# The selective scan's 384 tiles as one stream, with the side work between tiles

## The edit

1. Each engine has one loop over all images, `for g, j in scan_turns()`: g counts directions from -4 to 33, j the 12 tiles of each, and t = 12 g + j is the tile where 0 <= t < 384. In every turn an engine does its part of tile t and then the side work listed for this place: of the next direction (`due`), of the next image (`new`) and of the image before (`old`). A turn with t below 0 or above 383 has side work alone.
2. PE passes all side products through the one PSUM slot `m.s1`; `claim` waits until the product before it in the list `front_units` has been taken out. The fold, the spread and the skip term keep their places.
3. Softplus is one ACT instruction (`ACT.Softplus`) straight from PSUM, followed by a preload of the set with exp and ln. The steps on DVE (L1427 to L1442) are gone.
4. The convolution: nine taps as scaled copies on ACT, eight adds on POOL. The product dt*u, the normalising product of the output norm and all gates move from DVE to POOL; the square and the affine step move to ACT, as does the copy of y.
5. `dt`, `du`, `pad`, `ca`, `y0`, `y1` get tiles of their own, `zs` two, and x a third buffer. Three images are loaded at the start, then one for each image stored.
6. `store_dt` is issued by SP in turn 8 of the direction before; `load_tile` waits for its landing in turns 0 and 1 only. Even tiles are loaded from SP's queue, odd ones from ACT's, three tiles ahead of the decay.

The diff, cut to its core (the loops and waits that the prediction speaks of; signals and declarations are left out):

```diff
-def load_tile(eng, m, b, i):
-
-    k, j = divmod(i, NG)
-    rows = m.dtd[k % 2, DB * ORDER[j]:DB * (ORDER[j] + 1), :].rearrange("(d o) n -> d o n", o=1)
-    eng.dma_start(m.dts[i % DTS][:], rows.broadcast_to([DB, NS, N])).then_inc(m.s["B"].dt_in[i % DTS], 16)
+ADDS = {(1, 4): 1, (1, 6): 2, (1, 8): 3, (1, 10): 4, (2, 0): 5, (2, 2): 6, (2, 5): 7, (2, 7): 8}
+def load_tile(eng, m, t):
+
+    s = m.s["B"]
+    g, j = divmod(t, NG)
+    if j < 2:
+        eng.wait_ge(s.dt_out, 16 * (g + 1))
+    if t >= DTS:
+        eng.wait_ge(s.h, t - DTS + 1)
+    rows = m.dtd[g % 2, DB * ORDER[j]:DB * (ORDER[j] + 1), :].rearrange("(d o) n -> d o n", o=1)
+    eng.dma_start(m.dts[t % DTS][:], rows.broadcast_to([DB, NS, N])).then_inc(s.dt_in[t % DTS], 16)
 # PE
+    for g, j in scan_turns():
+        at, t, due, new, old = scan_place(g, j)
+        if 0 <= t + 2 < ALL_TILES:
+            spread_du(t + 2)
+        if j == 1 and due is not None:
+            project("dt", due, m.wdt, CP, s.dtp_ps)
+        if at == (0, 2) and new is not None:
+            claim(("sums", new))
+            norm_tensor(nc, pe, m, m.s1[0:CP, 0, 0:2 * NC], turns("B", new))
+        if at == (1, 2) and old is not None:
+            pe.wait_ge(s.yz, old + 1)
+            outer("out0", old, 0)
+        if j == 3 and due is not None:
+            project("b", due, m.xbw, P, s.brep_ps)
+        if at == (0, 4) and old is not None:
+            pe.wait_ge(s.ysb, NHF * (old + 1))
+            average("mean", old, s.mean_ps)
+        if at == (1, 4) and old is not None:
+            outer("out1", old, 1)
+        if j == 5 and due is not None:
+            project("c", due, m.xcw, P, s.crep_ps)
+        if at == (0, 7) and old is not None:
+            pe.wait_ge(s.sq, old + 1)
+            average("var", old, s.var_ps)
+        if at == (0, 9) and new is not None:
+            inner("xh", new, 0, s.xh_ps)
+        if at == (0, 11) and new is not None:
+            inner("z", new, 1, s.z_ps)
+        if t % TILES == 3 and 0 <= t < ALL_TILES:
+            skip(t // TILES)
+        if 4 <= t <= ALL_TILES + 2 and t % BANDS == 1:
+            fold(t // BANDS - 1, 0)
+        if 4 <= t <= ALL_TILES + 2 and t % BANDS == 2:
+            fold(t // BANDS - 1, 1)
 # ACT
+    def softplus(due):
+
+        act.wait_ge(s.dtp_ps, due + 1)
+        if due:
+            act.wait_ge(s.dt_out, 16 * due)
+            act.wait_ge(s.scaled, due)
+        nc.scalar.activation(m.dt[:], s1[0:CP, :], ACT.Softplus, bias=m.dtb[:, due % KD:due % KD + 1]) \
+            .then_inc(s.soft, 1)
+        nc.scalar.preload_act_table_set("natural_log_exp_and_others")
+    for g, j in scan_turns():
+        at, t, due, new, old = scan_place(g, j)
+        if t == 0:
+            load_tile(nc.scalar, m, 1)
+        if 0 <= t < ALL_TILES:
+            decay(t)
+        if t % 2 == 0 and 0 <= t and t + 3 < ALL_TILES:
+            load_tile(nc.scalar, m, t + 3)
+        if j == 3 and due is not None:
+            softplus(due)
+        if at == (0, 3) and old is not None:
+            summed(old, 0)
+        if at == (0, 4) and old is not None:
+            summed(old, 1)
+        if j == 5 and due is not None:
+            copy_b(due)
+        if at == (0, 5) and new is not None:
+            norm_scalar(nc, act, m, turns("B", new))
+        if j == 7 and due is not None:
+            copy_c(due)
+        if at == (0, 7) and old is not None:
+            squared(old)
+        if j == 8 and due is not None:
+            high_du(due)
+        if at == (0, 9) and old is not None:
+            inverse(old)
+        if at == (0, 11) and new is not None:
+            inner(new)
+        if at == (1, 1) and old is not None:
+            affine(old)
+        if at == (1, 2) and new is not None:
+            raw_z(new)
+        if at == (1, 3) and new is not None:
+            tap(new, 0, old)
+        if at in ADDS and new is not None:
+            tap(new, ADDS[at], old)
+        if at == (2, 9) and new is not None:
+            gates(new)
 # DVE
+    for g, j in scan_turns():
+        at, t, due, new, old = scan_place(g, j)
+        if 0 <= t < ALL_TILES:
+            input_term(t)
+            states(t)
...
+        if at == (0, 5) and old is not None:
+            centered(old)
...
+        if j == 9 and due is not None:
+            low_du(due)
+        if at == (1, 3) and old is not None:
+            residual(old, 0)
+        if at == (1, 5) and old is not None:
+            residual(old, 1)
 # POOL
+        if 0 <= t < ALL_TILES:
+            readout(t)
+        if j == 4 and due is not None:
+            scaled(due)
+        if at == (0, 9) and old is not None:
+            normal(old)
+        if at == (1, 0) and old is not None:
+            gated(old)
+        if at in ADDS and new is not None:
+            add(new, ADDS[at])
+        if at == (2, 9) and new is not None:
+            gate_u(new)
+        if at == (2, 11) and new is not None:
+            gate_z(new)
 # SP
+    for g, j in scan_turns():
+        at, t, due, new, old = scan_place(g, j)
+        if j == 8 and due is not None:
+            store_dt(due)
+        if 0 <= t < ALL_TILES and t % 2 == 0:
+            load_tile(sp, m, t)
+        if at == (1, 10) and old is not None:
+            store(old)
+        if at == (2, 0) and new is not None and 3 <= new + 1 < B:
+            load(new + 1)
```

More of the change, by code:

```diff
@@ new lines, in scan_tensor, with claim, project, inner @@
+def scan_tensor(nc, pe, m):
+    s = m.s["B"]
+    begin(pe, m, "B")
+    units = front_units()
+    before = {unit: units[i - 1] for i, unit in enumerate(units) if i}
+    def claim(unit):
+        kind, of = before.get(unit, (None, 0))
+        if kind == "dt":
+            pe.wait_ge(s.soft, of + 1)
+        if kind == "b":
+            pe.wait_ge(s.brep, of + 1)
+        if kind == "c":
+            pe.wait_ge(s.crep, of + 1)
+        if kind == "sums":
+            pe.wait_ge(m.i.sums_used, turns("B", of) + 1)
+        if kind == "mean":
+            pe.wait_ge(s.cen, of + 1)
+        if kind == "var":
+            pe.wait_ge(s.var_ln, of + 1)
+        if kind == "xh":
+            pe.wait_ge(s.xh, of + 1)
+        if kind == "z":
+            pe.wait_ge(s.z_raw, of + 1)
+        if kind == "out0":
+            pe.wait_ge(m.i.x_done, NC * turns("B", of) + 1)
+        if kind == "out1":
+            pe.wait_ge(m.i.x_done, NC * turns("B", of) + 2)
+    def project(kind, due, wt, rows, ready):
+        claim((kind, due))
+        k = due % KD
+        if kind == "dt" and k == 0:
+            pe.wait_ge(s.u, due // KD + 1)
+        for f in range(NHF):
+            last = nc.tensor.matmul(m.s1[0:rows, f, :], wt[:, k, :], steps_of(m.u[:], k, f, f + 1),
+                                    start=True, stop=True)
+        last.then_inc(ready, 1)
+    def inner(kind, new, o, ready):
+        claim((kind, new))
+        pe.wait_ge(m.i.xn, NC * (turns("B", new) + 1))
@@ L1210, in project, with average @@
[L1210 to L1223 removed]
+        last.then_inc(ready, 1)
+    def average(kind, old, ready):
+        claim((kind, old))
+        for f in range(NHF):
+            last = nc.tensor.matmul(m.s1[0:CP, f, :], m.mean[:], m.y0[:, f * HF:(f + 1) * HF], start=True, stop=True)
+        last.then_inc(ready, 1)
@@ new lines, in outer, with skip @@
+    def outer(kind, old, c):
+        claim((kind, old))
+        for f in range(NHF):
+            last = nc.tensor.matmul(m.s1[0:CP, f, :], m.outw[:, c * CP:(c + 1) * CP], m.y0[:, f * HF:(f + 1) * HF],
+                                    start=True, stop=True)
+        last.then_inc(s.out_ps, 1)
+    def skip(b):
+        pe.wait_ge(s.u, b + 1)
+        if b:
+            pe.wait_ge(s.ysb, NHF * b)
+        for f in range(NHF):
+            nc.tensor.matmul(m.px[0:CP, f, :], m.diag[:], m.u[:, f * HF:(f + 1) * HF],
+                             start=True, stop=False, skip_group_check=True)
@@ L1228, in spread_du, with fold @@
         last.then_inc(s.du_ps, 1)
[L1230 to L1234 removed]
+    def fold(group, f):
+        pe.wait_ge(s.hc, BANDS * (group + 1))
+        for t in range(BANDS * group, BANDS * (group + 1)):
+            g, j = divmod(t, NG)
+            k = g % KD
             v, band = divmod(j, BANDS)
```

538 lines of the change are left out of this document (241 added, 297 removed).

## What the kernel has to compute

```
xh, z = split(x @ in_proj_w.T)
xc = silu(depthwise_conv3x3(xh) + conv_b)
xs = xc in four orders: rows, columns, and both reversed
dts, Bs, Cs = split(x_proj_w[k] @ xs[k])           # 12, 16, 16 rows, k = 0..3
dt = softplus(dt_projs_w[k] @ dts + dt_projs_b[k])
for t in range(L):                                 # state h: 96 channels x 16
    h = h * exp(dt[t] * A) + (dt[t] * u[t]) * B[t]
    y[t] = sum_n(h * C[t]) + D * u[t]
y = sum of the four directions, each back in the order of rows
y = layer_norm(y) * g + b
out = (y * silu(z)) @ out_proj_w.T
```

## Baseline

| what | value |
|---|---|
| median of 3 runs | 8041.63 us (8033.96 to 8047.45) |
| span of the profiled execution | 8047.3 us, inside the range of the runs; no time beside the span is given for it |
| busy share of the span | PE 81%, DVE 66%, ACT 41%, POOL 16% |
| layer B, from the first statistics to the last residual | 1785 to 4346 us |
| mean granted TensorE clock | 0.869 |

### Profiler output for the unedited kernel

One profiled execution on the slowest core, in us unless ns is written; L12 is line 12 of the kernel. 1 busy time (PEld: TensorE's weight loads), 2 busy tenths in 40 slices (PEclk: granted clock), 3 DMA queues, 4 the chain that ended last, 5 costly groups with the idle time before them and its releaser, 6 DMA issues. The chain is left out here.

```text
span 8047.3 us, 84058 instructions
## 1 busy us (share of the span) xinstructions
PE 6483.4 (81%) x31128; PEld 2521.5 (31%) x31128; DVE 5304.1 (66%) x5566; ACT 3265.6 (41%) x3578; POOL 1311.1 (16%) x804
## 2 busy tenths in 40 slices
PE   5999999976565665666666999999999998778877
PEld 1222222212222222222222444444444443333333
DVE  5777777767787686787777666666666664444444
ACT  2555555543233233232232444444444444333333
POOL 0111111003343352343432000000000000000001
PEclk8999999996676666766767999999999999889888
DMA  2111111113233242333332111111111100322222
GB/s 69 52 52 51 49 46 52 51 38 97 80 97 89 78 108 76 82 101 83 92 89 79 31 31 33 42 32 33 42 31 32 41 28 26 89 78 82 72 74 65
DMA packets 207236, 497.14 MB, mean 62 GB/s; under 512 B 50470, under 2 KB 55838, under 8 KB 206828
## 3 DMA queue, kind: packets, MB, share of 16 engines
q1 hardware_dynamic: 169963, 371.02, 16.2%
q10 hardware_dynamic: 26112, 100.67, 4.9%
q0 software_dynamic: 10752, 20.08, 0.9%
HBM read 367.20 MB, written 102.38 MB: 58 GB/s over the span
## 5 line engine op out<-in xcount | busy, mean ns | idle before, releaser
L933 DVE TENSOR_REDUCE mx<-ring 128x1 f32<-128x1024 f32 (+1 forms) x1920 | 2171.4, 1138 | 897.2 <-PE ring L678 376.5
L829 ACT ACTIVATE pt<-ring 128x1024 f32<-128x1024 f32 (+1 forms) x1920 | 1868.5, 981 | 2181.5 <-PE ring L704 1060.3
L1516 POOL TENSOR_TENSOR hc<-hs,crep 128x1024 f32<-128x1024 f32 x384 | 957.0, 2492 | 1595.8 <-DVE hs L1475 1542.8
L728 PE MATMUL px<-pt,vo 128*32 128x512 f32 (+3 forms) x8064 | 1188.8, 580 | 7.6 <-ACT pt L829 7.5
L1226 PE MATMUL ring<-duh,spread 96*128 96x512 f32 x1536 | 678.5, 583 | 635.2 <-DVE hs L1475 600.7
L675 PE MATMUL ring<-kb,qb 96*128 96x512 bf16 x3072 | 1076.8, 392 | 118.0 <-ACT pt L829 39.2
L702 PE MATMUL ring<-qb,kb 99*128 99x512 bf16 x3072 | 1071.8, 390 | 26.8 <-DVE mx L933 13.5
L1475 DVE TENSOR_TENSOR_SCAN hs<-dts,ring 128x1024 f32<-128x1024 f32 x384 | 878.0, 2286 | 264.5 <-ACT dts L1370 233.8
L678 PE MATMUL ring<-hot,rq 128*128 128x512 f32 x1536 | 803.4, 582 | 0.0
L704 PE MATMUL ring<-rq,hot 128*128 128x512 f32 x1536 | 800.7, 581 | 0.0
L1226 PEld LDWEIGHTS ring<-duh,spread 96*128 96x128 f32 x1536 | 382.1, 273 | 1198.3 <-DVE hs L1475 1006.2
(11 more groups left out here) (168 smaller groups left out, 6027.8 us busy)
## 6 DMA issues: line engine op xcount, KB each, us to landing
dts<-dt_rows SPq DMA_DIRECT2D x192, 512.0 KB
dts<-dt_rows ACTq DMA_DIRECT2D x192, 512.0 KB
qk_parts<-part SPq DMA_DIRECT2D x192, 192.0 KB, 2.4
qb<-qk_parts SPq DMA_DIRECT2D x192, 96.0 KB
kb<-qk_parts SPq DMA_DIRECT2D x192, 96.0 KB
ocm<-os SPq DMA_DIRECT2D x576, 32.0 KB
rb<-reciprocals POOLq DMA_DIRECT2D x288, 64.0 KB, 2.6
qb<-qk_parts SPq DMA_DIRECT2D x192, 64.0 KB
```

Of the source, the lines that this page charges most:

```text
L728: last = nc.tensor.matmul(m.px[32 * g:32 * g + 32, h % 2, lo - f * HF:hi - f * HF], m.vo[img % 2][:, t, VW * head:VW * head + VC], pt[:, l ...
L829: nc.scalar.activation(pt, ps, ACT.Exp, scale=1.0 if L == "C" else HD ** -0.5).then_inc(s.pt, 1)
L933: nc.vector.tensor_reduce(out, ps, AX.X, ALU.max).then_inc(s.mx_used, 1)
L1516: nc.gpsimd.tensor_tensor(m.hc[i % HCS][:], m.hs[i % HSS][:], m.crep[k % 2][:], ALU.mult).then_inc(s.hc, 1)
```

## Forecast, written ahead of the run

Transfers were taken to bound the scan layer, with DVE close behind: 8 images at 204 us make 1632 instead of 2474.7 us, -843; +13 at the front and +5 at the end give -825, so 7216 us, range 7110 to 7400.

## Measured

New time over old: 0.894, so faster.

The changed kernel takes 7193.2 us (median of 4 runs, 7166.9 to 7201.2) against 8042.6 us for the kernel before. The ratio is 0.894, with a 95% interval of 0.892 to 0.896: 849 us less. The prediction was 7216 us, in a range of 7110 to 7400. The profiled execution has a span of 7199.4 us.

A forecast was written before the change was run, and what follows sets the result against it.

The forecast's parts named there:

- What bounds the kernel now: Second layer, the scan: no engine full; 86.2 us between images, softplus and dt*u on DVE, waits for dt tiles.
- The gap between images: Between one image's last scan and the next's first: 86 us at each of seven borders goes, if work fits beside tiles.
- about 2 us at most each: DVE's low halves and the apply: waiting for POOL, taking DVE from 182 to as much as 194 us an image.
- the slower rival: POOL becomes the bound if its 16 new instructions cost 11.7 us each: over 8042 us, chance 0.03.
- So the longest server is DMA: Scan tiles' loads: 28.3 MB an image at 138 GB/s, 205 us; 204 us an image taken as the pace.
- the first rival: Scan tiles: transfers keep up and DVE sets the pace, 190 us an image, 7105 us; chance 0.14.
- The queue part: Odd tiles' loads on the scalar queue: already there in the kernel before, so worth nothing.
- Slack: Four dt buffers: 6 us of delay on ACT or DVE can pass before DMA runs dry.
- the second rival: A new wait between tiles, from side work in order or PE's low clock: 7345 to 7455 us, chance 0.22.
- Front and end: First image's start, up to its first scan: +13 us; last image's output chain: +5 us.
- The sum: Scan stretch of 2474.7 us becomes 1632, -843; with +13 and +5 at its ends, -825 us.
- What would show it: Profile signs: ACT's pre-decay idle from DMA in most tiles, DMA share just above 0.5, DVE over 85%, POOL about 75%.

The follow-up runs named there:

- Run 7: Softplus alone as one ACT instruction a half, in the kernel before, images still one after the other: 7679.3 us, ratio 0.955.
- run 3: The changed kernel with the low half of dt*u computed by POOL in turn 8 instead of DVE in turn 9: 7145.7 us, ratio 0.888.
- run 5: The changed kernel with a third zs buffer and the low half of dt*u on POOL together: 7101.0 us, ratio 0.883.
- run 8: The changed kernel with six dt buffers instead of four and ACT's loads five tiles ahead: 7183.1 us, ratio 0.893.
- run 1: The changed kernel with a tile's rows reordered so that its load spreads over sixteen DMA engines: 7182.0 us, ratio 0.893.
- Run 4: The changed kernel with all tile loads, odd ones too, on SP's queue and none on ACT's: 7203.9 us, ratio 0.896.
- run 2: The changed kernel with a third zs buffer, so ACT's copy of z need not wait for POOL's output gate: 7160.2 us, ratio 0.890.
- run 9: The changed kernel with a memset of an unused tile on DVE behind every third scan, 128 in all: 7245.6 us, ratio 0.900.

## Looking back

### Why the prediction was right, and where its steps were off

**What bounds the kernel now.** Right: the borders and softplus were the two places where the time lay. Run 7 gives them 522 and 355 us, with softplus taken first.

**The gap between images** went as a whole. The stream's tile takes what the tile of run 7 takes.

**DVE.** 182 to 194 us an image were predicted and 188 taken. It is busy 183.1 us; with the gaps of some 4 us, which the sum of separate durations contains (a tile pair back to back takes 3.50 us), this is 187 us, and 199.7 with its waits for others. The addend "about 2 us at most each" for the low halves was mis-sized: the wait is 1.7 us on average but reaches 5.8 us. The apply (L423, 793 ns) did not wait at all.

**POOL.** 158 us were predicted, 150.8 measured, 75% of the pace as said. The product dt*u takes 2.4 us in row order and 2.9 in column order, 2.68 on average: not nothing, but 1.3 us an image, and far from the 11.7 us each of the slower rival. `gate_u` took 3.10 us instead of 2.36, but that is no price of its own: in run 3, where DVE has no low half beside it, it took 2.38.

**ACT and PE.** ACT is busy 98.6 us instead of 120, PE 161 instead of near 150, at a clock of 0.87 where "above 0.8" was said.

**DMA.** The mechanism fails here: "So the longest server is DMA". The 138 GB/s were read in stretches of 21 to 26 us, in which DVE did wait for them. What held them to that rate there was not tried; it was no ceiling for eight engines. In the change itself DMA moved 203 GB/s from 2450 to 2455 us, at a busy share of 0.52. In the stream the same eight engines moved 147 GB/s once DVE had less to do (run 5), two more buffers took the waits away without a gain (run 8), and sixteen engines took them away for 8 us (run 1). The 204 us an image came out near the measured 199.7 because DVE's 183.1 us of work and 16.6 us of idle time end close to it; the route to the number was wrong, and that its size was right was luck, by the nearness of two servers. The mechanism of the first rival, given 0.14, is the nearer one. Its 190 us an image and 7105 us lacked the waits, and run 5, with the two delays out, took 190.6 us and 7101.

**Whether DVE alone is the bound** is answered in part. 117 us more on DVE cost 56 us, and 121 us more of transfers cost 34. Both servers are near enough to the pace that each delays it in some turns. DVE with what holds it up is the larger: its two removable delays gave 72 us together, the transfers 8.

**The queue part** was put at nothing. Run 4 gives it up to 14 us in the stream; since the kernel before already had two queues, it brought the change nothing all the same.

**Slack.** Four buffers were enough (run 8). What the step missed is the turn of the gates' copy: "perhaps 2 us of waiting for the last add" looked at (2, 9), and the wait that cost time stood at (1, 2), 5.9 us for POOL's output gate. It is the second rival in small, a new wait between tiles, worth 28 us of the 1597 (run 2).

**Front and end.** +13 and +5 were predicted, +10.9 and +4.2 measured. Of the terms, the eight adds took 20 us where 19 were said; the others were not looked at one by one.

**The sum** was -825 us; it is -848 in the span, with -878 in the tiles, +15 at their two ends and +14 of scatter behind the layer.

**What would show it.** DMA share 0.51 and 139 GB/s, DVE at 92%, POOL at 75%, PEclk 0.87 and ACT's idle before the decay put down to DMA came true, but for "in most tiles": the wait stood before 138 of 384 decays. This last sign does not tell a pace-setter from a server that is merely late, and was a poor test.

### What to carry to other kernels

A rate read while an engine waits for loads is what was moved, and a limit only once faster transfers have been tried: the wait of 272.5 us before the decays was worth about 8 us, and the test is what the wait hands on to the engine with the least idle time. When side work is laid between the steps of a stream, add up that engine's idle time by releaser and look at the waits on buffer reuse that are queued ahead of its supplier; here one more buffer gave 28 us. Work that VectorE does on two SBUF tensors costs more than its own time while GpSimd is busy three quarters of the time, so it is counted at the mean of such an instruction, or moved.

### What the runs showed of the hardware

- DVE and POOL hold each other up. The low half at 2193.43 lasted 6.96 us instead of 1.19, until 1.1 us after the end of the last of three POOL instructions that followed on each other without a gap. DVE's products and residuals that read one operand from PSUM stayed at 1.21 and 1.22 us beside the same POOL work. The Trainium skill has this rule in SBUF — State Buffer, section "SBUF: two separate sides": the two share a pair of ports, and the one that comes second is blocked while the first runs; the trace agrees, but DVE was not let in between the three. In other turns it was: the low half at 1991.99 lasted 4.61 us, to 1996.60, and POOL's gate behind the readout, begun at 1995.49, took 3.31 us instead of 2.39.
- In run 9 the sides change. Behind a memset of 0.91 us the low half took 1.16 us, while POOL's two readouts took 6.61 us together instead of 4.7. What decides who waits is not settled by these runs. DVE's timeline (first) and POOL's (second):

```profile
2207.17 0.91 DVE L1593 MEMSET spare<- 96x1024 f32 x1 [0.16 <-issue]
2208.01 1.16 DVE L1572 TENSOR_TENSOR duh<-du,duh 96x1024 fp32r<-96x1024 f32 x1
```

```profile
2204.76 6.61 POOL L1628 TENSOR_TENSOR hc<-hs,crep 128x1024 f32<-128x1024 f32 x2
```

- A server can be late at 138 of 384 tiles and hand on less than a tenth of the waiting: at most 25.6 of 272.5 us.
- An unchanged stretch of 3700 us scattered by 26 us over thirteen executions (3690 to 3716), more than the effects of runs 1, 4 and 8.
